# A gather-bound recommendation MLP: 16 tiles and a table scan, or 17 tiles of falling height without the scan

## The chip, the cores and the metric

The kernel runs on one core of a Trainium2 chip. The metric is device time in microseconds of one execution; lower is better. A profiled execution gives a span (first to last instruction of the program), which is a little shorter than the device time.

## The reference

2048 samples. For each, 28 rows of 64 float32 are looked up (one by user id, one by item id, 26 by the sparse features, each from a table of its own), laid side by side (1792 values), and sent through a two-layer network.

```python
ue = user_emb[user_ids]
ie = item_emb[item_ids]
se = jax.vmap(lambda t, idx: t[idx], in_axes=(0, 1), out_axes=1)(sparse_tables, sparse_features)
se = se.reshape(se.shape[0], -1)
concat = jnp.concatenate([ue, ie, se], axis=-1)
h = jax.nn.relu(concat @ W1 + b1)        # W1: 1792 x 128
raw = h @ W2 + b2                        # W2: 128 x 1
return jax.nn.sigmoid(raw)
```

The user and item tables have 125000 rows, a sparse table 12500.

## The kernel before

**Tiles.** 2048 samples are 16 tiles of 128 samples, one sample to a partition. Two tiles (slots `s` = 0 and 1) make a step; there are 8 steps. Each slot has one buffer `x[s]` of 128 x 1792.

**Gathers (POOL, GpSimd, L202 to L227).** For a tile, GpSimd issues one indirect DMA for each looked-up row: 128 row numbers, one in each partition, fetch 128 rows of 256 bytes into 64 columns of `x[s]` (L216). A tile of the first two steps takes 28 gathers. The later 12 tiles leave out the last two fields (26 gathers), except that slot 1 still gathers the last field (27), because the scan below makes three of the four (field, slot) blocks. That is 4 x 28 + 6 x 26 + 6 x 27 = 430 gathers. They stand in two loops whose body is one step (L222, L225).

**The scan (L252 to L277, L298 to L309, L439 to L450).** The last two tables are read whole into SBUF (SP, L190 to L196), split by ScalarE and VectorE into three bf16 parts (`high_mid`, `low`), and for each later step VectorE makes 100 masks that TensorE multiplies with the table, which picks the wanted rows for three blocks of 128 samples into `picked_ps`.

**Row numbers (VectorE, L279 to L291).** All ids are loaded by three DMAs (L183, L330, L331). `table_rows` wraps and clamps them in three instructions; tiles 0 and 1 go straight to `rows[s]`, the other 14 in one go to `later_rows`, from which ScalarE copies the next tile's numbers (L362).

**Network (TensorE, ScalarE, VectorE).** A tile's 14 chunks of 128 features go in groups of 4, 4, 4, 1 and, where gathered, 1. `turn` (L417) waits for a group's gathers and transposes its chunks into PSUM, ScalarE moves them to SBUF (L357), `multiply` (L431) adds them to `h_ps[s]`. `head` (VectorE, L245) applies the relu, weighs by W2 and sums; after the last tile one sigmoid (L402) and one store (L199) of all 2048 scores end the program.

**Order.** Each engine runs its instructions in the order of the code; semaphores tie the engines together. GpSimd waits only for row numbers (`rows_ready`, L213).

Of the kernel before, what the change touches and what calls it, by code (L numbers as in the profile page):

```python
# [5 lines left out]
ALU = mybir.AluOpType  # L22
ACT = mybir.ActivationFunctionType
F32 = mybir.dt.float32
BF16 = mybir.dt.bfloat16
# [3 lines left out]
P = 128  # L29
SLOTS = 2  # L30
AHEAD = 2
DMA_INC = 16
GATHERED = [(0, 4), (4, 8), (8, 12), (12, 13)]
FULL = GATHERED + [(13, 14)]
FIRST_SCANNED = 2
SCANNED = 2
BLOCKS = [(0, 0), (0, 1), (1, 0)]
REACH = 100
MASKS = 10
AT_ONCE = 5  # L40
PIECE = 5
LOADED = 2
SPREAD = 112


def rec_mlp(nc, user_ids, item_ids, sparse_ids, user_emb, item_emb, sparse_tables, W1, b1, W2, b2,
# [6 lines left out]
    tiles = B // P  # L53
    steps = tiles // SLOTS
    chunks = features // P
    per_chunk = P // emb
    first_scanned_field = fields - SCANNED
    holders = sparse_vocab // REACH
    scans = steps - FIRST_SCANNED
    width = len(BLOCKS) * P  # L60

    table_cols = [(P * BLOCKS.index((a, 0)), P * sum(t == a for t, _ in BLOCKS)) for a in range(SCANNED)]
    block_cols = [[(a, P * n) for n, (a, slot) in enumerate(BLOCKS) if slot == s] for s in range(SLOTS)]
    rounds = REACH // MASKS
    pieces = SCANNED * REACH // PIECE
    loads = pieces // LOADED
    cols = PIECE * emb
    later_tiles = tiles - SLOTS
    assert item_emb.shape == user_emb.shape and features == (fields + 2) * emb
    assert tiles * P == B and steps * SLOTS == tiles and hidden == P and SCANNED == per_chunk == 2  # L70
    assert GATHERED[-1][1] == chunks - 1 and FULL[-1][1] == chunks
    assert holders * REACH == sparse_vocab and holders <= P and rounds * MASKS == REACH <= 256

    sparse_rows = sparse_tables.rearrange("f v e -> (f v) e")
    widest = max(b - a for a, b in FULL)

    def groups_of(i):
        return FULL if isinstance(i, int) and i < FIRST_SCANNED else GATHERED

    def half(i, s):  # L80

        return groups_of(i) is GATHERED and (SCANNED - 1, s) not in BLOCKS

    def group_base(i):

        if isinstance(i, int) and i < FIRST_SCANNED:
            return i * (SLOTS * len(FULL))
        return i * (SLOTS * len(GATHERED)) + FIRST_SCANNED * SLOTS * (len(FULL) - len(GATHERED))

    def rounds_after(i):  # L90

        tile = [1, 1, 1, 1, 1] if groups_of(i) is FULL else [2, 1, 1, 1]
        assert SLOTS * sum(tile) == rounds
        return tile

    with ExitStack() as ctx:  # L96
# [11 lines left out]
        scan_ids = sb("scan_ids", [1, scans * width], I32)  # L108
        scan_ids_f = sb("scan_ids_f", [1, scans * width])
        wrap = sb("wrap", [P, fields + 2])  # L110
        wrap_later = sb("wrap_later", [P, later_tiles, fields + 2])
        later_rows = sb("later_rows", [P, later_tiles, fields + 2])
        rows = [sb(f"rows{s}", [P, fields + 2], U32) for s in range(SLOTS)]
        warm = sb("warm", [1, 1])
        w1 = sb("w1", [P, chunks, hidden])
        w1_scan = sb("w1_scan", [P, SCANNED, hidden])
# [5 lines left out]
        numbers = sb("numbers", [P, REACH + 1])  # L122
        x = [sb(f"x{s}", [P, features]) for s in range(SLOTS)]
# [4 lines left out]
        loaded_rows = [sb(f"loaded_rows{k}", [holders, LOADED * cols]) for k in range(2)]  # L128

        high_mid = sb("high_mid", [holders, SCANNED * REACH, 2 * emb], BF16)  # L130
        low = sb("low", [holders, SCANNED * REACH, 2 * emb], BF16)
        zeros = sb("zeros", [holders, width], BF16)
        wanted = sb("wanted", [holders, width])
        reach_of = sb("reach_of", [holders, width], BF16)
        mask = [sb(f"mask{k}", [holders, width], BF16) for k in range(MASKS)]
        picked = sb("picked", [P, width])

        xt_ps = [psum(f"xt_ps{k}", [P, widest * P]) for k in range(2)]
        h_ps = [psum(f"h_ps{s}", [P, 512]) for s in range(SLOTS)]
        split_ps = [psum(f"split_ps{k}", [P, 512]) for k in range(2)]  # L140
        spread_ps = split_ps[0]
        reach_of_ps = psum("reach_of_ps", [P, 512])
        picked_ps = psum("picked_ps", [P, 512])
        reach_words = reach_of_ps.bitcast(U32)[:holders, :width // 2]
        reach_ps = reach_of_ps.bitcast(BF16)[:holders, :width]

        pair_loaded = sem("pair_loaded")
        fields_loaded = sem("fields_loaded")
        scan_ids_loaded = sem("scan_ids_loaded")
        scan_ids_ready = sem("scan_ids_ready")  # L150
        index_step = sem("index_step")
        rows_ready = sem("rows_ready")
        later_rows_ready = sem("later_rows_ready")
        weights_loaded = sem("weights_loaded")
        scan_loaded = sem("scan_loaded")
        head_loaded = sem("head_loaded")
        ones_ready = sem("ones_ready")
        zeros_ready = sem("zeros_ready")
        gathered = [[sem(f"gathered_{s}_{g}") for g in range(len(FULL))] for s in range(SLOTS)]
# [5 lines left out]
        rows_in = [sem(f"rows_in_{k}") for k in range(2)]  # L165
        loads_used = sem("loads_used")
        split_in = sem("split_in")
        split_step = sem("split_step")
        split_done = sem("split_done")
        ids_spread = sem("ids_spread")  # L170
        reach_step = sem("reach_step")
        mask_ready = sem("mask_ready")
        mask_used = sem("mask_used")
        picked_ready = sem("picked_ready")
        picked_moved = sem("picked_moved")
# [5 lines left out]
        @block.sync  # L181
        def _(sp):
            sp.dma_start(pair_ids[:, 0, :], user_ids.rearrange("(p t) -> p t", p=P)).then_inc(pair_loaded, DMA_INC)  # L183
            sp.dma_start(eye[:], ident).then_inc(weights_loaded, DMA_INC)
            sp.dma_start(b1_row[:], b1.rearrange("(a n) -> a n", a=1)).then_inc(weights_loaded, DMA_INC)
            sp.dma_start(w1[:], W1.rearrange("(c p) n -> p c n", p=P)).then_inc(weights_loaded, DMA_INC)

            for a in range(SCANNED):
                table = sparse_tables[first_scanned_field + a].rearrange("(p r) e -> p (r e)", r=REACH)
                with sp.Fori(0, loads // (2 * SCANNED)) as r:  # L190
                    for k in range(2):
                        part = table[:, bass.ds(r * (2 * LOADED * cols) + k * LOADED * cols, LOADED * cols)]

                        sp.wait_ge(loads_used, r * 2 + (a * loads // SCANNED + k + 1))
                        sp.dma_start(loaded_rows[k][:SPREAD, :], part[:SPREAD]).then_inc(rows_in[k], DMA_INC)
                        sp.dma_start(loaded_rows[k][SPREAD:, :], part[SPREAD:]).then_inc(rows_in[k], DMA_INC)  # L196

            sp.wait_ge(y_ready, 1)
            sp.dma_start(out.rearrange("(p t) a -> p (t a)", p=P), y[:]).then_inc(stored, DMA_INC)  # L199
            sp.wait_ge(stored, DMA_INC)  # L200

        @block.gpsimd  # L202
        def _(pool):
            def gather_tile(i, s, groups, last_field):
                parts = [range(first * per_chunk, last * per_chunk) for first, last in groups]
                if last_field:
                    parts.append([fields + 1])
                for g, part in enumerate(parts):
                    for f in part:
                        if f in (0, 2):  # L210


                            pool.wait_ge(rows_ready, i * (2 * SLOTS) + (2 * s + 1 + f // 2))  # L213
                            pool.nop(nofuse=True)  # L214
                        table = (user_emb, item_emb)[f] if f < 2 else sparse_rows
                        nc.gpsimd.indirect_dma_start(  # L216
                            out=x[s][:, f * emb:(f + 1) * emb], out_offset=None, in_=table,
                            in_offset=bass.IndirectOffsetOnAxis(ap=rows[s][:, f:f + 1], axis=0),
                            element_offset=max(f - 2, 0) * sparse_vocab * emb,
                        ).then_inc(gathered[s][g], DMA_INC)  # L220

            with pool.Fori(0, FIRST_SCANNED) as i:  # L222
                for s in range(SLOTS):
                    gather_tile(i, s, FULL, False)
            with pool.Fori(FIRST_SCANNED, steps) as i:  # L225
                for s in range(SLOTS):
                    gather_tile(i, s, GATHERED, half(i, s))  # L227

        @block.vector
        def _(dve):  # L230

            def table_rows(ids, w, to, size, counter, n, done):
                nc.vector.tensor_scalar(w, ids, 0.0, float(size), ALU.is_lt, ALU.mult).then_inc(counter, 1)
                dve.wait_ge(counter, n + 1)
# [32 lines left out]
            def masks(u):  # L267
                n = u * 5
                with dve.Fori(0, rounds) as j:
                    for k in range(MASKS):  # L270
                        if k == 0:
                            dve.wait_ge(reach_step, n + 5)
# [267 lines left out]
```

## Time and profile before

| | |
|---|---|
| device time, median of 2 runs | 551.0 us (550.92 to 551.08) |
| span of the profiled execution | 548.5 us |
| difference between that span and the median (outside the program's instructions) | 2.5 us |
| POOL busy | 406.1 us (74%), 430 of its 434 instructions are gathers |
| TensorE busy | 385.4 us (70%) |
| VectorE busy | 288.2 us (53%) |
| ScalarE busy | 76.7 us (14%) |

The profiled execution's own device time is not listed; its span is, and the 2.5 us beside it is taken as fixed. Idle time ended by "issue" is time in which the engine waited for nothing that the profile shows. Busy time of GpSimd is rough.

### The profile page before, as it was taken

The numbers are of one execution on the slowest core, as the hardware profiler recorded it, in microseconds if no ns is written. First come the engines' busy times: TensorE is split into PE (matmuls) and PEld (weight loads), VectorE is DVE, ScalarE is ACT, GpSimd is POOL, SyncE is SP. The second block draws the span as 40 slices with busy tenths as digits, with TensorE's granted clock in tenths as the row PEclk, the third lists the DMA queues.
The fourth block names the chain that finished last, engine by engine and source line by source line (L and its number), as shares of the span: only waits on it lengthen the run. The fifth ranks groups of instructions, "written<-read, shape, count | busy, mean of one in ns | idle before, by whom it ended". The sixth has DMA issues, their size and how long they took to land.

```text
span 548.5 us, 10904 instructions
## 1 busy us (share of the span) xinstructions
PE 385.4 (70%) x3146; PEld 316.5 (58%) x3146; DVE 288.2 (53%) x803; ACT 76.7 (14%) x192; POOL 406.1 (74%) x434
## 2 busy tenths in 40 slices
PE   0342331898699799797979979699796979952443
PEld 0231320696667668586767857578585866842232
DVE  6558887786286457463673635646365563600000
ACT  2245554000010001000010100101001000100000
POOL 5777777777777777777777777777777777777773
PEclk9999999999799999797997979989797897975555
DMA  7445554333333333233323333333233333333331
GB/s 170 72 73 121 119 120 73 29 27 27 28 28 28 27 26 28 26 26 26 26 26 26 27 26 27 26 26 26 25 27 28 25 28 27 28 26 26 28 26 16
DMA packets 20141, 22.25 MB, mean 41 GB/s; under 512 B 8310, under 2 KB 10743, under 8 KB 20123
## 3 DMA queue, kind: packets, MB, share of 16 engines
q0 software_dynamic: 13760, 14.12, 31.0%
q1 hardware_dynamic: 5322, 7.40, 4.6%
q10 hardware_dynamic: 1042, 0.48, 0.4%
q8 instruction: 13, 0.21, 0.1%
q14 instruction: 4, 0.03, 0.0%
HBM read 21.96 MB, written 0.01 MB: 40 GB/s over the span
## 4 chain that ended last, share of the span: by engine, by line
POOL 72%; issue 25%; DMA 1%; PE 1%; POOLq 1%; ACT 0%; DVE 0%; ACTq 0%; DVEq 0%
POOL x L216 72%; DMA x<-L_rec_sparse_tables_dram,rows 1%; DMA field_ids<-n_r_sparse_features_dram 1%; PE h_ps L431 1%; PE xt_ps L417 0%; POOLq L96 0%; POOLq L225 0%; ACT xt L357 0%; PE h_ps L435 0%; POOLq L213 0%; POOLq L214 0%; ACTq L330 0%; ACT y L402 0%; DVE weighed L245 0%; ACT xt L356 0%
## 5 line engine op out<-in xcount | busy, mean ns | idle before, releaser
L216 POOL DMA_INDIRECT x<-L_rec_sparse_tables_dram,rows x398 | 375.6, 944 | 121.3 <-issue 121.3
L276 DVE TENSOR_SCALAR mask<-reach_of_ps,numbers 125x384 bf16<-125x384 bf16 x600 | 203.2, 410 | 157.9 <-PE picked_ps L446 156.5
L446 PE MATMUL picked_ps<-mask,high_mid 125*128 125x256 bf16 (+1 forms) x1200 | 214.2, 261 | 4.6 <-issue 1.0
L446 PE MATMUL picked_ps<-mask,low 125*128 125x256 bf16 (+1 forms) x1200 | 209.6, 258 | 0.0
L417 PE MATMUL xt_ps<-eye,x 128*128 128x128 f32 x212 | 46.6, 344 | 114.4 <-DMA x<-L_rec_sparse_tables_dram,rows 114.3
L446 PEld LDWEIGHTS picked_ps<-mask,high_mid 125*128 125x128 bf16 (+1 forms) x1200 | 104.9, 103 | 32.3 <-issue 17.9
L446 PEld LDWEIGHTS picked_ps<-mask,low 125*128 125x128 bf16 (+1 forms) x1200 | 102.5, 103 | 11.6
L417 PEld LDWEIGHTS xt_ps<-eye,x 128*128 128x128 f32 x212 | 30.1, 172 | 125.0 <-DMA x<-L_rec_sparse_tables_dram,rows 123.2
L431 PE MATMUL h_ps<-w,xt 128*128 128x128 f32 x424 | 76.0, 326 | 31.4 <-ACT xt L357 30.3
L357 ACT COPY xt<-xt_ps 128x512 f32<-128x512 f32 (+1 forms) x68 | 33.3, 490 | 393.9 <-PE xt_ps L417 393.0
L431 PEld LDWEIGHTS h_ps<-w,xt 128*128 128x128 f32 x424 | 63.7, 226 | 39.5 <-ACT xt L357 36.5
L245 DVE SCALAR_TENSOR_TENSOR weighed<-h_ps,w_all 128x128 f32<-128x128 f32 x16 | 4.6, 290 | 70.0 <-PE h_ps L435 40.2
L305 DVE TENSOR_TENSOR split_ps<-split_ps,high_mid 125x320 f32<-125x320 f32 x40 | 19.8, 495 | 11.3 <-ACT split_ps L372 10.9
L307 DVE CAST high_mid<-split_ps 125x320 f32 x40 | 19.7, 492 | 5.9 <-DVE split_ps L305 0.2
L309 DVE TENSOR_TENSOR low<-split_ps,high_mid 125x320 f32 x40 | 19.7, 492 | 4.9
L216 POOL DMA_INDIRECT x<-in_L_rec_user_emb_dram,rows x16 | 15.2, 952 | 8.3 <-issue 4.6
L372 ACT COPY split_ps<-loaded_rows 125x320 f32<-125x320 f32 x40 | 17.2, 429 | 18.9 <-DVE low L309 18.5
L369 ACT CAST high_mid<-loaded_rows 125x320 bf16<-125x320 f32 x40 | 18.2, 456 | 5.1 <-DMA loaded_rows<-L_rec_sparse_tables_dram 4.5
L216 POOL DMA_INDIRECT x<-in_L_rec_item_emb_dram,rows x16 | 15.1, 944 | 4.9 <-issue 4.9
L469 PE MATMUL h_ps<-b_row,ones_row 1*128 1x128 f32 x32 | 11.7, 463 | 1.5 <-DVE weighed L245 1.5
L454 PE MATMUL split_ps<-scan_ids_f,ones_row 1*128 (+1 forms) x12 | 6.2, 596 | 8.7 <-DVE low L309 8.7
L472 PE MATMUL h_ps<-w_scan,picked 128*128 128x128 f32 x36 | 11.6, 457 | 0.0
(41 smaller groups left out, 70.0 us busy)
## 6 DMA issues: line engine op xcount, KB each, us to landing
x<-L_rec_sparse_tables_dram,rows POOLq DMA_INDIRECT x398, 3.3
loaded_rows<-L_rec_sparse_tables_dram SPq DMA_DIRECT2D x20, 280.0 KB
w<-in_L_rec_W_dram SPq DMA_DIRECT2D x1, 896.0 KB
loaded_rows<-L_rec_sparse_tables_dram SPq DMA_DIRECT2D x20, 32.5 KB
x<-in_L_rec_user_emb_dram,rows POOLq DMA_INDIRECT x16
x<-in_L_rec_item_emb_dram,rows POOLq DMA_INDIRECT x16
field_ids<-n_r_sparse_features_dram ACTq DMA_DIRECT2D x1, 208.0 KB, 3.0
w_scan<-in_L_rec_W_dram ACTq DMA_DIRECT2D x4, 32.0 KB
```

Of the source, the lines that this page charges most:

```text
L216: nc.gpsimd.indirect_dma_start(out=x[s][:, f * emb:(f + 1) * emb], out_offset=None, in_=table, in_offset=bass.IndirectOffsetOnAxis(ap=rows ...
L276: nc.vector.tensor_scalar(mask[k][:], reach_ps, numbers[:holders, bass.ds(j * MASKS + k, 1)], None, ALU.is_equal).then_inc(mask_ready, 1)
L305: nc.vector.tensor_tensor(rest, rest, high_mid[:, here, :emb], ALU.subtract).then_inc(split_step, 1)
L307: nc.vector.tensor_copy(high_mid[:, here, emb:], rest).then_inc(split_step, 1)
L309: nc.vector.tensor_tensor(low[:, here, :emb], rest, high_mid[:, here, emb:], ALU.subtract).then_inc(split_done, 1)
L357: nc.scalar.copy(xt[n % 2][:, :size], xt_ps[n % 2][:, :size]).then_inc(moved, 1)
L369: nc.scalar.copy(high_mid[:, m * PIECE:(m + 1) * PIECE, :emb], piece)
L372: nc.scalar.copy(split_ps[m % 2][:holders, :cols].rearrange("p (r e) -> p r e", e=emb), piece).then_inc(split_in, 1)
L417: mm = nc.tensor.transpose(xt_ps[n % 2][:, (c - first) * P:(c - first + 1) * P], x[s][:, c * P:(c + 1) * P], eye[:])
L431: mm = nc.tensor.matmul(h_ps[s][:, :hidden], xt[n % 2][:, (c - first) * P:(c - first + 1) * P], w1[:, c, :], start=False, stop=(c == group ...
L446: mm = nc.tensor.matmul(picked_ps[:, at:at + size], part[:, bass.ds(j * MASKS + (a * REACH + k), 1), :].rearrange("p r e -> p (r e)"), mas ...
L469: nc.tensor.matmul(h_ps[s][:, :hidden], ones_row[:], b1_row[:], start=True, stop=False)
```

## The change

The scan and all that serves it go: the table load, the split, the masks, their matmuls, `picked`. All 28 rows of every sample are gathered. The samples are cut into 17 tiles whose heights are 128, 127, 126 and so on down to 114, then 121 and 112; every instruction of a tile, its 28 gathers too, is as high as its tile. That makes 17 x 28 = 476 gathers, in straight code without loops. Each tile has its own `x`, its own semaphores and its own three id loads (two on SP of 4 bytes to a partition, one on ACT of 104 bytes to a partition). GpSimd waits for both halves of a tile's row numbers before the tile's first gather. TensorE transposes one group ahead of its multiplication. Every tile has its own sigmoid and its own store.

```diff
-GATHERED = [(0, 4), (4, 8), (8, 12), (12, 13)]
-FULL = GATHERED + [(13, 14)]
+GROUPS = [(0, 4), (4, 8), (8, 12), (12, 13), (13, 14)]
+HEIGHTS = [128, 127, 126, 125, 124, 123, 122, 121, 120, 119, 118, 117, 116, 115, 114, 121, 112]
...
-        x = [sb(f"x{s}", [P, features]) for s in range(SLOTS)]
+        x = [sb(f"x{t}", [P, features]) for t in range(tiles)]
...
         def _(sp):
-            sp.dma_start(pair_ids[:, 0, :], user_ids.rearrange("(p t) -> p t", p=P)).then_inc(pair_loaded, DMA_INC)
+            def ids_of(t):
+                n, at = HEIGHTS[t], begins[t]
+                for i, ids in enumerate((user_ids, item_ids)):
+                    sp.dma_start(pair_ids[:n, i, t:t + 1], ids[at:at + n].rearrange("(p a) -> p a", a=1)).then_inc(ids_loaded[t], DMA_INC)
+
+            ids_of(0)
...
+            for t in range(1, tiles):
+                ids_of(t)
+            for t in range(tiles):
+                sp.wait_ge(y_ready, t + 1)
+                sp.dma_start(out[begins[t]:begins[t] + HEIGHTS[t], :], y[:HEIGHTS[t], t:t + 1]).then_inc(stored, DMA_INC)
...
         def _(pool):
+            for t in range(tiles):
+                pool.wait_ge(rows_ready, 2 * (t + 1))
+                for g, (first, last) in enumerate(GROUPS):
+                    for f in range(first * per_chunk, last * per_chunk):
+                        n = HEIGHTS[t]
                         table = (user_emb, item_emb)[f] if f < 2 else sparse_rows
                         nc.gpsimd.indirect_dma_start(
-                            out=x[s][:, f * emb:(f + 1) * emb], out_offset=None, in_=table,
-                            in_offset=bass.IndirectOffsetOnAxis(ap=rows[s][:, f:f + 1], axis=0),
+                            out=x[t][:n, f * emb:(f + 1) * emb], out_offset=None, in_=table,
+                            in_offset=bass.IndirectOffsetOnAxis(ap=rows[:n, t, f:f + 1], axis=0),
                             element_offset=max(f - 2, 0) * sparse_vocab * emb,
-                        ).then_inc(gathered[s][g], DMA_INC)
-
-            with pool.Fori(0, FIRST_SCANNED) as i:
-                for s in range(SLOTS):
-                    gather_tile(i, s, FULL, False)
-            with pool.Fori(FIRST_SCANNED, steps) as i:
-                for s in range(SLOTS):
-                    gather_tile(i, s, GATHERED, half(i, s))
+                        ).then_inc(gathered[t][g], DMA_INC)
...
         def _(dve):
+            for t in range(tiles):
+                n = HEIGHTS[t]
+                dve.wait_ge(ids_loaded[t], 3 * DMA_INC)
+                table_rows(pair_ids[:n, :, t], wrap[:n, t, 0:2], rows[:n, t, 0:2], vocab, 4 * t)
+                table_rows(field_ids[:n, t, :], wrap[:n, t, 2:], rows[:n, t, 2:], sparse_vocab, 4 * t + 2)
+            nc.vector.memset(ones_row[:], 1.0).then_inc(ones_ready, 1)
...
         def _(pe):
             pe.wait_ge(weights_loaded, 3 * DMA_INC)
             pe.wait_ge(ones_ready, 1)
+            steps = [(t, g) for t in range(tiles) for g in range(groups)]
+            turn(*steps[0])
+            for now, then in zip(steps, steps[1:]):
+                turn(*then)
+                multiply(*now)
+            multiply(*steps[-1])
```

**GpSimd's queue.** First the two loop bodies of before (a step with 28 and 28 gathers, run twice; a step with 26 and 27, run six times), then the end of the queue now. A row is an instruction or a run of equal ones; `128x64` is partitions by elements.

```order
L216 DMA x<-in_L_rec_user_emb_dram,rows 128x64
L216 DMA x<-in_L_rec_item_emb_dram,rows 128x64
L213 REGISTER_ALU
L216 DMA x<-in_L_rec_sparse_tables_dram,rows 128x64 x24
L213 REGISTER_ALU
L216 DMA x<-in_L_rec_user_emb_dram,rows 128x64
L216 DMA x<-in_L_rec_item_emb_dram,rows 128x64
L213 REGISTER_ALU
L216 DMA x<-in_L_rec_sparse_tables_dram,rows 128x64 x25
L225 REGISTER_ALU
L225 COMPARE_AND_BRANCH
```

```order
L117 DMA x<-in_L_rec_user_emb_dram,rows 114x64
L117 DMA x<-in_L_rec_item_emb_dram,rows 114x64
L117 DMA x<-in_L_rec_sparse_tables_dram,rows 114x64 x26
L117 DMA x<-in_L_rec_user_emb_dram,rows 121x64
L117 DMA x<-in_L_rec_item_emb_dram,rows 121x64
L117 DMA x<-in_L_rec_sparse_tables_dram,rows 121x64 x26
L117 DMA x<-in_L_rec_user_emb_dram,rows 112x64
L117 DMA x<-in_L_rec_item_emb_dram,rows 112x64
L117 DMA x<-in_L_rec_sparse_tables_dram,rows 112x64 x26
```

The queue now holds nothing but gathers, 28 to a tile, with no register or branch instruction between them.

**VectorE's queue, about `ones_row`.** Before, `ones_row` (which TensorE's first instruction waits for) is set after the row numbers of all tiles in six groups of three; now the row numbers of each tile are made on their own, the last tile's are shown, and the heads follow.

```order
L233 TENSOR_SCALAR wrap_later<-field_ids 128x14x26
L235 TENSOR_TENSOR wrap_later<-wrap_later,field_ids 128x14x26
L237 TENSOR_SCALAR later_rows<-wrap_later 128x14x26
L292 MEMSET ones_row 1x128
L295 MEMSET zeros 125x192
L296 MEMSET low 125x200x32
```

```order
L127 TENSOR_SCALAR wrap<-field_ids 112x26
L129 TENSOR_TENSOR wrap<-wrap,field_ids 112x26
L131 TENSOR_SCALAR rows<-wrap 112x26
L138 MEMSET ones_row 1x128
L146 SCALAR_TENSOR_TENSOR weighed,raw<-h_ps,w_all 128x128
L146 SCALAR_TENSOR_TENSOR weighed,raw<-h_ps,w_all 127x128
```

Seventeen times six instructions, each tile's behind a wait for its ids, now stand ahead of `ones_row` and of the first head.

**TensorE's queue at the end.** The last instructions of before, then of now.

```order
L417 MATMUL xt_ps<-eye,x 128x128 x4
L431 MATMUL h_ps<-w,xt 128x128 x4
L417 MATMUL xt_ps<-eye,x 128x128
L420 MATMUL xt_ps<-eye,x 64x128
L431 MATMUL h_ps<-w,xt 128x128
L435 MATMUL h_ps<-w_scan,xt 128x128
```

```order
L195 MATMUL xt_ps<-eye,x 128x112
L208 MATMUL h_ps<-w,xt 112x128 x4
L195 MATMUL xt_ps<-eye,x 128x112
L208 MATMUL h_ps<-w,xt 112x128 x2
```

The transposition of the last chunk now stands behind the multiplication of the third group, and one transposition and two multiplications remain behind the last gather.

## Rows read from the trace of the kernel before

**Rows 1.** The page: span, GpSimd's busy time, the chain that ended last.

```profile
span 548.5 us, 10904 instructions
...
PE 385.4 (70%) x3146; PEld 316.5 (58%) x3146; DVE 288.2 (53%) x803; ACT 76.7 (14%) x192; POOL 406.1 (74%) x434
...
POOL 72%; issue 25%; DMA 1%; PE 1%; POOLq 1%; ACT 0%; DVE 0%; ACTq 0%; DVEq 0%
```

**Rows 2.** Source line L216: ns min/median/max, first and last start; landing.

```profile
L216 POOL DMA_INDIRECT x<-L_rec_sparse_tables_dram,rows x398: 940/944/987, 6.9 to 539.9; - x199
...
DMA to landing us min/median/max: 2.3/3.3/3.9
```

**Rows 3.** Timeline, first 14 us: start, duration, instruction, idle before and its releaser.

```profile
3.15 0.17 DVE L237 TENSOR_SCALAR rows<-wrap 128x2 uint32<-128x2 f32 x1
...
4.22 1.08 POOL L216 DMA_INDIRECT x<-in_L_rec_user_emb_dram,rows  x1 [3.77 <-DVE rows L237]
4.23 0.20 DVE L233 TENSOR_SCALAR wrap<-field_ids 128x26 f32<-128x26 int32 x1 [0.91 <-DMA field_ids<-n_r_sparse_features_dram]
...
4.68 0.18 DVE L237 TENSOR_SCALAR rows<-wrap 128x26 uint32<-128x26 f32 x1
...
5.60 0.94 POOL L216 DMA_INDIRECT x<-in_L_rec_item_emb_dram,rows  x1 [0.30 <-issue]
...
9.89 5.39 DVE L296 MEMSET low<- 125x6400 uint32 x1 [1.28 <-issue]
10.64 0.94 POOL L216 DMA_INDIRECT x<-L_rec_sparse_tables_dram,rows  x1 [0.30 <-issue]
```

**Rows 4.** Timeline of the end: the last gather, and TensorE behind one group.

```profile
539.59 1.12 PE L417 MATMUL xt_ps<-eye,x 128*128 128x128 f32 x4 [7.00 <-DMA x<-L_rec_sparse_tables_dram,rows]
539.95 0.94 POOL L216 DMA_INDIRECT x<-L_rec_sparse_tables_dram,rows  x1 [0.30 <-issue]
...
541.38 2.08 PE L431 MATMUL h_ps<-w,xt 128*128 128x128 f32 x8 [0.67 <-ACT xt L357]
...
543.25 0.42 PE L417 MATMUL xt_ps<-eye,x 128*128 128x128 f32 x1
...
544.40 0.80 PE L431 MATMUL h_ps<-w,xt 128*128 128x128 f32 x2 [0.51 <-ACT xt L357]
...
546.35 0.31 ACT L402 ACTIVATE y<-raw,b_all 128x16 f32<-128x16 f32 x1 [2.01 <-DVE weighed L245]
```

**Rows 5.** Busy time by stretch: PE, PEld, DVE, ACT, POOL; clock, DMA share, GB/s.

```profile
192.00:258.00 66.00, 56.53 (x492) 46.19 (x490) 36.60 (x109) 5.08 (x14) 49.85 (x54) 0.91 0.32 27
...
500.00:526.00 26.00, 8.58 (x32) 6.53 (x31) 0.30 (x2) 1.44 (x3) 19.82 (x21) 0.50 0.34 27
```

**Rows 6.** DMA queues of the page (q0 GpSimd, q1 SP, q10 ACT): packets, MB, share.

```profile
q0 software_dynamic: 13760, 14.12, 31.0%
q1 hardware_dynamic: 5322, 7.40, 4.6%
q10 hardware_dynamic: 1042, 0.48, 0.4%
```

**Rows 7.** SP's DMA issues in the timeline: 1 row, 112 rows, 13 rows.

```profile
0.75 0.41 SPq L183 DMA_DIRECT2D pair_ids<-in_r_user_ids_dram  x1
...
1.71 0.33 SPq L185 DMA_DIRECT2D b_row<-in_L_rec_b_dram  x1
...
19.88 0.32 SPq L195 DMA_DIRECT2D loaded_rows<-L_rec_sparse_tables_dram  x1
20.38 0.32 SPq L196 DMA_DIRECT2D loaded_rows<-L_rec_sparse_tables_dram  x1
```

**Rows 8.** Tile `pair_ids`: issue to landing of the id loads.

```profile
DMA to landing us min/median/max: 1.7/1.8/2.0
```

**Rows 9.** Groups of instructions by shape: TensorE's transpositions and multiplications.

```profile
L431 PE MATMUL h_ps<-w,xt 128*128 128x128 f32 x424 | 76.0, 326 | 31.4 <-ACT xt L357 30.3
...
L417 PE MATMUL xt_ps<-eye,x 128*128 128x128 f32 x212 | 46.6, 344 | 114.4 <-DMA x<-L_rec_sparse_tables_dram,rows 114.3
```

More of the change, by code:

```diff
@@ L52, in rec_mlp @@
     features, hidden = W1.shape
-    tiles = B // P
-    steps = tiles // SLOTS
+    tiles = len(HEIGHTS)
+    begins = [sum(HEIGHTS[:t]) for t in range(tiles)]
     chunks = features // P
     per_chunk = P // emb
[L57 to L72, printed above, removed]
-    sparse_rows = sparse_tables.rearrange("f v e -> (f v) e")
[L75 to L94, printed above, removed]
+    columns = fields + 2
+    widest = max(b - a for a, b in GROUPS)
+    groups = len(GROUPS)
+    assert item_emb.shape == user_emb.shape and features == columns * emb
+    assert sum(HEIGHTS) == B and max(HEIGHTS) <= P and hidden == P and GROUPS[-1][1] == chunks
+    sparse_rows = sparse_tables.rearrange("f v e -> (f v) e")
     with ExitStack() as ctx:
@@ L107, in rec_mlp @@
         field_ids = sb("field_ids", [P, tiles, fields], I32)
[L108 to L113, printed above, removed]
+        wrap = sb("wrap", [P, tiles, columns])
+        rows = sb("rows", [P, tiles, columns], U32)
         warm = sb("warm", [1, 1])
         w1 = sb("w1", [P, chunks, hidden])
-        w1_scan = sb("w1_scan", [P, SCANNED, hidden])
         b1_row = sb("b1_row", [1, hidden])
@@ L203, in _ @@
         def _(pool):
[L204 to L214, printed above, removed]
+            for t in range(tiles):
[3 more added lines that the diff above has]
+                        n = HEIGHTS[t]
@@ L267, in masks @@
[L267 to L272, printed above, removed]
-                        if k % AT_ONCE == 0:
-                            dve.wait_ge(mask_used, u * REACH + (j * MASKS + (k + AT_ONCE)))
-                        nc.vector.tensor_scalar(mask[k][:], reach_ps, numbers[:holders, bass.ds(j * MASKS + k, 1)], None,
-                                                ALU.is_equal).then_inc(mask_ready, 1)
@@ L311, in _, with table_rows @@
[L311 to L326 removed]
+            def table_rows(ids, w, to, size, n):
+                nc.vector.tensor_scalar(w, ids, 0.0, float(size), ALU.is_lt, ALU.mult).then_inc(index_step, 1)
+                dve.wait_ge(index_step, n + 1)
+                nc.vector.tensor_tensor(w, w, ids, ALU.add).then_inc(index_step, 1)
+                dve.wait_ge(index_step, n + 2)
+                nc.vector.tensor_scalar(to, w, 0.0, float(size - 1), ALU.max, ALU.min).then_inc(rows_ready, 1)
@@ new lines, in _ @@
+            for t in range(tiles):
[4 more added lines that the diff above has]
+            nc.vector.memset(ones_row[:], 1.0).then_inc(ones_ready, 1)
+            dve.wait_ge(head_loaded, 2 * DMA_INC)
+            for t in range(tiles):
+                dve.wait_ge(multiplied, (t + 1) * groups)
+                if t > 0:
+                    dve.wait_ge(raw_ready, t)
+                nc.vector.scalar_tensor_tensor(
+                    out=weighed[:HEIGHTS[t], :], in0=h_ps[t % 2][:HEIGHTS[t], :hidden], scalar=0.0,
+                    in1=w2_all[:HEIGHTS[t], :], op0=ALU.max, op1=ALU.mult,
+                    accum_out=raw[:HEIGHTS[t], t:t + 1]).then_inc(raw_ready, 1)
@@ L347, in move @@
-            def move(i, s, g):
-                first, last = groups_of(i)[g]
-                n = s * len(groups_of(i)) + g
-                size = (last - first) * P
-                act.wait_ge(turned, group_base(i) + (n + 1))
-                act.wait_ge(multiplied, group_base(i) + (n + 1))
-                if half(i, s) and g == len(GATHERED) - 1:
-                    nc.scalar.copy(xt[n % 2][:emb, size:size + P], xt_ps[n % 2][:emb, size:size + P])
-                nc.scalar.copy(xt[n % 2][:, :size], xt_ps[n % 2][:, :size]).then_inc(moved, 1)
@@ L378, in step @@
-            def step(i, scan):
-                for s in range(SLOTS):
-                    for g in range(len(groups_of(i))):
-                        move(i, s, g)
-                        if isinstance(i, int) and i == 0:
-                            for m in range(split_per_group):
-                                split_piece((s * len(FULL) + g) * split_per_group + m)
-                    if not (isinstance(i, int) and i == steps - 1):
-                        next_rows(i, s)
-                if scan is not None:
-                    act.wait_ge(picked_ready, scan + 1)
-                    nc.scalar.copy(picked[:], picked_ps[:, :width]).then_inc(picked_moved, 1)
@@ L392, in _ @@
-            split_per_group = pieces // (SLOTS * len(FULL))
-            act.wait_ge(later_rows_ready, 2)
-            step(0, None)
-            step(1, 0)
-            with act.Fori(FIRST_SCANNED, steps - 1) as i:
-                step(i, i - 1)
-            step(steps - 1, None)
-            act.wait_ge(head_loaded, 2 * DMA_INC)
-            act.wait_ge(raw_ready, tiles + AHEAD)
-            nc.scalar.activation(y[:], raw[:], ACT.Sigmoid, bias=b2_all[:, 0:1]).then_inc(y_ready, 1)
+            for t in range(2, tiles):
+                fields_of(t)
@@ new lines, in _, with score @@
+            act.wait_ge(head_loaded, 2 * DMA_INC)
+            def score(t):
+                act.wait_ge(raw_ready, t + 1)
+                nc.scalar.activation(y[:HEIGHTS[t], t:t + 1], raw[:HEIGHTS[t], t:t + 1], ACT.Sigmoid,
+                                     bias=b2_all[:HEIGHTS[t], 0:1]).then_inc(y_ready, 1)
+            for t in range(tiles):
+                for g, (first, last) in enumerate(GROUPS):
+                    n = t * groups + g
+                    act.wait_ge(turned, n + 1)
+                    if n >= 2:
+                        act.wait_ge(multiplied, n - 1)
+                    to, of = (b[n % 2][:].rearrange("p (c q) -> p c q", q=P)[:, :last - first, :HEIGHTS[t]] for b in (xt, xt_ps))
+                    nc.scalar.copy(to, of).then_inc(moved, 1)
+                    if g == 1 and t > 0:
+                        score(t - 1)
@@ new lines, in turn @@
+            def turn(t, g):
+                first, last = GROUPS[g]
+                n = t * groups + g
+                pe.wait_ge(gathered[t][g], (last - first) * per_chunk * DMA_INC)
+                if n >= 2:
+                    pe.wait_ge(moved, n - 1)
+                for c in range(first, last):
+                    mm = nc.tensor.transpose(xt_ps[n % 2][:, (c - first) * P:(c - first) * P + HEIGHTS[t]],
+                                             x[t][:HEIGHTS[t], c * P:(c + 1) * P], eye[:HEIGHTS[t], :HEIGHTS[t]])
+                mm.then_inc(turned, 1)
@@ new lines, in multiply @@
+            def multiply(t, g):
+                first, last = GROUPS[g]
+                n = t * groups + g
+                if g == 0:
+                    if t >= 2:
+                        pe.wait_ge(raw_ready, t - 1)
+                    nc.tensor.matmul(h_ps[t % 2][:HEIGHTS[t], :hidden], ones_row[:, :HEIGHTS[t]], b1_row[:], start=True, stop=False)
+                pe.wait_ge(moved, n + 1)
+                for c in range(first, last):
+                    mm = nc.tensor.matmul(h_ps[t % 2][:HEIGHTS[t], :hidden], xt[n % 2][:, (c - first) * P:(c - first) * P + HEIGHTS[t]],
+                                          w1[:, c, :], start=False, stop=(c == chunks - 1))
+                mm.then_inc(multiplied, 1)
```

238 lines of the change are left out of this document (12 added, 226 removed).

## The prediction

> **What bounds the kernel now.** I read the page's chain first: GpSimd's own time is 72% of it and "issue" between its instructions another 25%; GpSimd is the engine to look at although TensorE and VectorE are busy for 70% and 53% [rows 1]. Then line L216: the gathers of the sparse tables, 398 of 430, take 940 to 987 ns with a median of 944, from the start to the end of the program [rows 2]. Nothing varies. The second gather starts at 5.60 us [rows 3], the 430th at 539.95 us [rows 4], so the pace is (539.95 - 5.60) / 428 = 1.2485 us: 0.944 us that show as busy and 0.30 us that show as "issue". Even where a loop ends this pace holds, so the branches lie beneath it.
>
> Three parts make the span: 4.22 us to the first gather, the gathers at their pace, and 548.5 - 539.95 = 8.55 us from the start of the last gather to the end. Beside the span 2.5 us go to the median of 551.0. So the question is what a gather of 112 to 127 rows costs on GpSimd, and no row of this trace has one: all are 128 high.
>
> **What goes away.** The scan's 2400 matmuls, 600 masks and table loads are off the chain. Does their work slow the gathers? In 192 to 258 us VectorE is busy for 36.60 of 66 us, and 54 gathers take 49.85 us, 0.923 us of busy time a start; in 500 to 526 us VectorE is busy for 0.30 us, and 21 gathers take 19.82 us, 0.944 [rows 5] (the small difference is a gather cut by the edge of a stretch: 66 / 1.2485 is 52.9). A VectorE memset of 5.39 us at 9.89 us lies over gathers that still take 0.94 us [rows 3]. The scan's removal is worth 0 on the path; its cover, GpSimd's pace, stays. The Trainium skill, page "SBUF — State Buffer", section "🔬 SBUF: two separate sides", says that a VectorE operation in a two-port mode keeps GpSimd from writing its descriptors. By that rule taking VectorE's work away could quicken the gathers; the rows show no such wait here, so the sum takes nothing for it.
>
> **What is added on the path.**
>
> Gathers: 17 x 28 = 476 instead of 430, 46 more. At an unchanged pace 46 x 1.2485 = +57.4 us. The cost by height has two ends from the rows: all of the pace is fixed (594.3 us for 476), or all of it goes with the rows. The heights sum to 2048, so 28 x 2048 = 57,344 rows at 1.2485 / 128 = 9.75 ns are 559.3 us, 35.0 us less. The nearest rows for a DMA's cost by its height are SP's issues: 1 row 0.33 us, 112 rows 0.32, 13 rows 0.32 [rows 7]. They are another queue, but they don't move with height, so I take the fixed end and keep -35 us for the range.
>
> Start: the user ids go out at 0.75 us with 0.41 us of issue [rows 7], the item ids behind them at about 1.2 on the same queue; landing takes up to 2.0 us [rows 8], so 3.2 us. Then two groups of three VectorE instructions at 0.63 us (4.23 to 4.86) make 4.5 us, and the first gather starts 0.9 us behind its row numbers (3.32 to 4.22) [rows 3]: 5.3 instead of 4.22, +1.1 us, since GpSimd now waits for both halves.
>
> End: behind the last gather's start come 3.3 us of landing [rows 2], one transposition 0.42, the multiplication of the fourth group 0.80 with ScalarE's copy beneath it, that of the fifth 0.80, some 0.4 for the head, and 2.15 from the sigmoid's start to the end [rows 4]: 7.9 instead of 8.55, -0.6 us. The multiplication of the third group (2.08 us) stands before the last transposition, and fits into the 2.5 us between the 474th and the 476th gather.
>
> Sum: 57.4 + 1.1 - 0.6 = +57.9 us, so 551.0 + 57.9 = **609 us**, a span of about 606.4.
>
> **What costs nothing, and its cover.** Ids: 51 small loads instead of 3. Each row of them is at least one DMA packet; the page's queues give 0.4% of 16 x 548.5 us over 1042 packets, 34 ns, and 4.6% over 5322, 76 ns [rows 6]. If all 3 x 127 rows of tile 1 went through one DMA engine they would take 13 to 29 us behind some 9 us of W1, while GpSimd needs them 28 gathers after 5.3 us, at 40 us. Should that cover fail, some 10 us are lost once; I add them to the upper end. VectorE makes the row numbers of all tiles before `ones_row` and before any head, so TensorE starts late: one engine that carried every odd load (3 x 495 rows by the shares below) would take 50 to 113 us. Nobody loses by that: each tile has its own `x`, so GpSimd waits for no buffer, and TensorE needs 14 x (46.6 + 76.0) / 212 = 8.1 us a tile [rows 9], or 14 x (1.12 + 2.08) / 4 = 11.2 us at the pace of the end [rows 4], against 35.0 us of gathers a tile; it has caught up within a few tiles. The 17 sigmoids and stores lie beneath gathers but for the last.
>
> This case holds from 574 us (all cost by rows) to 619 us (late ids).
>
> **The rivals.** All three turn on how a gather is spread over the 16 DMA engines. Today's gather makes 13760 / 430 = 32 packets and 32.8 KB [rows 6], which fits 16 engines with 8 rows and one completion each. On SP's queue a load of 13 rows seems to use 13 engines: taking away one packet for each row and 16 completions for each other wide load, 5322 packets leave 580 for the 20 pairs of 112 and 13 rows, 29 a pair, 16 + 13. If a gather too uses as many engines as divide its height, the 17 heights use 16, 1, 14, 5, 4, 3, 2, 11, 15, 7, 2, 13, 4, 5, 6, 11 and 16 engines, 135 in all instead of 17 x 16 = 272, with 495 rows on the fullest engine instead of 136. The Trainium skill, page "DMA: Bandwidth & Descriptors", section "🔬 Why a DMA increments its semaphore by 16 and not by 1", states this rule (the largest number up to 16 that divides the slowest dimension, 127 partitions on one engine) for both kinds of queue, and for GpSimd's has the engines taken in turn. The rows of SP's queue agree; for a gather no row here tells.
>
> *A, GpSimd's time goes with the engines used: faster.* Over 28 gathers a tile 28 x 137 = 3836 engine shares are saved. A share is at most 1.2485 us / 16 = 78 ns, which would save 299 us (310 us); at half, 150 us (459 us). It decides from 57.9 / 3836 = 15 ns a share: above it the kernel is faster than before, from 18 ns by over 2%. For it: writing to 16 engines must be some part of the 1.25 us. Against it: SP's issues take the same for 1, 13 and 16 engines [rows 7].
>
> *B, GpSimd writes to all engines in step, one row each, so its time goes with the rows on the fullest engine: far slower.* 28 x (495 - 136) = 10,052 more steps at 0 to 156 ns (1.2485 / 8). The nearest row is the DMA engines' own pace: 31.0% of 16 x 548.5 us over 430 x 128 rows is 49 ns a row [rows 6], which gives +496 us, 1105 us; 23 ns would give 840. Against it stand the same issues of SP.
>
> *C, the gathers begin at the same engine each time, and that engine becomes the bound.* From tile 1 on it carries 487 rows x 28 x 49.4 ns = 674 us from 40 us on, against 35 us of issue a tile; its backlog never clears, and with the end of 7 us the time is about 721 us. If the engines are taken in turn, as the page has it, each has 6.3 us of work in 20 us, and C is nothing but a longer landing.
>
> **How the numbers follow.** The unchanged pace 0.45, A 0.28, B 0.16, C 0.11. The likeliest gives 609 us. The range 450 to 840 us takes in all of the first (574 to 619) and of C, some six tenths of A (shares up to 41 ns of 78, since some of the pace is surely fixed), and the cheap third of B, which leaves about 2 in 10 outside. Faster by over 2% (below 540 us) needs A at 18 ns or more: three quarters of it, 0.21. Within 2%, about what a measurement of this kernel can tell from no change, is A between 12 and 18 ns: 0.03. All else is slower by over 2%: 0.76.
>
> **What would show it.** In the trace of the changed kernel, line L117 by tile: starts 1.25 us apart in every tile prove the pace unchanged; 944 ns in the tiles of 128 and 112 and less between them is A; a tile of 127 rows that takes far more than its neighbours of 128 and 126 is B; an even pace with landings that grow to tens of us is C. The first gather should start near 5.3 us, the last near 599 us, and TensorE should first run late and then wait for gathers. The forecast is wrong if a gather's time on GpSimd depends on its height in any way stronger than in proportion.

## The result and the profile after

The changed kernel takes 764.49 us (764.39 to 764.59, 2 runs) against 551.0: 1.388 times as long, 95% interval 1.384 to 1.392. The forecast of 609 us had the sign and the engine right, the size wrong: +213 us instead of +58.

The page of the changed kernel, to set beside [rows 1] and [rows 6]: span; busy time; the chain; GpSimd's queue with packets, MB and share.

```profile
span 762.6 us, 2499 instructions
...
PE 176.6 (23%) x748; PEld 149.3 (20%) x748; DVE 23.7 (3%) x137; ACT 42.4 (6%) x104; POOL 592.1 (78%) x480
...
q0 software_dynamic: 24640, 15.37, 23.4%
...
POOL 77%; issue 20%; DMA 1%; PE 1%; DVE 0%; POOLq 0%; ACT 0%; SPq 0%; DVEq 0%
```

GpSimd bounds the kernel still (77% of the chain, and 20% between its instructions); no other engine is busy for more than 23%. Line L117, which answers to [rows 2], shows that its instructions are no longer alike (ns min/median/max, first and last start), and how long their data take to land:

```profile
L117 POOL DMA_INDIRECT x<-L_rec_sparse_tables_dram,rows x442: 918/1113/2547, 7.5 to 751.3; - x148
...
DMA to landing us min/median/max: 2.3/3.5/8.7
```

The timeline of GpSimd, which answers to [rows 3] and [rows 4]: the first gather and the last of the tile of 128 rows; the first, and the seventh to ninth, of 127; the first of the tiles of 126, 125, 124, 123, 122, the first tile of 121, and 120 rows; the third and the last of 112 (start, duration, instruction, idle before it):

```profile
4.87 1.10 POOL L117 DMA_INDIRECT x<-in_L_rec_user_emb_dram,rows  x1 [4.42 <-DVE rows L131]
...
38.73 0.94 POOL L117 DMA_INDIRECT x<-L_rec_sparse_tables_dram,rows  x1 [0.30 <-issue]
39.98 2.55 POOL L117 DMA_INDIRECT x<-in_L_rec_user_emb_dram,rows  x1 [0.31 <-issue]
...
57.07 2.55 POOL L117 DMA_INDIRECT x<-L_rec_sparse_tables_dram,rows  x1 [0.30 <-issue]
63.81 2.54 POOL L117 DMA_INDIRECT x<-L_rec_sparse_tables_dram,rows  x1 [4.20 <-issue]
66.66 2.54 POOL L117 DMA_INDIRECT x<-L_rec_sparse_tables_dram,rows  x1 [0.31 <-issue]
...
130.43 0.97 POOL L117 DMA_INDIRECT x<-in_L_rec_user_emb_dram,rows  x1 [0.30 <-issue]
...
166.33 1.19 POOL L117 DMA_INDIRECT x<-in_L_rec_user_emb_dram,rows  x1 [0.30 <-issue]
...
208.21 1.28 POOL L117 DMA_INDIRECT x<-in_L_rec_user_emb_dram,rows  x1 [0.30 <-issue]
...
252.62 1.40 POOL L117 DMA_INDIRECT x<-in_L_rec_user_emb_dram,rows  x1 [0.30 <-issue]
...
300.46 1.66 POOL L117 DMA_INDIRECT x<-in_L_rec_user_emb_dram,rows  x1 [0.30 <-issue]
...
355.44 1.00 POOL L117 DMA_INDIRECT x<-in_L_rec_user_emb_dram,rows  x1 [0.30 <-issue]
...
392.11 0.98 POOL L117 DMA_INDIRECT x<-in_L_rec_user_emb_dram,rows  x1 [0.31 <-issue]
...
720.60 0.92 POOL L117 DMA_INDIRECT x<-L_rec_sparse_tables_dram,rows  x1 [0.30 <-issue]
751.32 0.92 POOL L117 DMA_INDIRECT x<-L_rec_sparse_tables_dram,rows  x1 [0.30 <-issue]
```

Read the durations against the share s, the rows on the fullest engine when a gather uses the largest number of engines up to 16 that divides its height. Heights 128, 127, 126, 125, 124, 123, 122 have s = 8, 127, 9, 25, 31, 41, 61 and take 0.944, 2.54, 0.98, 1.19, 1.28, 1.40, 1.66 us, in this order. From 126 to 127 rows the cost rises by 1.57 us for 118 more rows of share: 13.3 ns a row, the same slope as from 125 to 122 (0.47 us for 36, 13.1 ns). So the cost follows the divisor, not the height: 126 rows on 14 engines cost nearly what 128 on 16 do.

Why do 16 engines in parallel cost GpSimd by the longest share? The page's packets bear on it. Call one row to be moved an entry, and the last entry of a gather on an engine, which counts up the semaphore, its completion. Let a packet hold up to 16 entries (16 rows of 256 bytes), and let **every** engine get s entries and a completion for each gather, those without rows empty ones of 4 bytes. Over the 17 heights, one gather of each needs 38 packets an engine, with 17 completions 55, so 55 x 16 x 28 = 24,640 packets: exactly the row above. The bytes agree: 57,344 rows are 14.68 MB, the empty entries 0.66, the completions 0.03, together 15.37. If only the engines with rows got entries it would be 12,964 packets. So GpSimd fills the queues of all 16 engines to the same length and pads those that have nothing to move. That its time goes with this length is what the durations show; whether it writes one entry for 16 engines at a time or 16 one by one, no run separates.

The sum against the forecast, from the profiled execution: first gather at 4.87 instead of 5.3 us (-0.4); first to last gather's start 746.45 instead of 593.3, which is 609 less the other terms (+153.1); from there to the end 11.3 instead of 7.9 (+3.4); beside the span 1.9 instead of 2.5 (-0.6): +155.5, which is 764.5 - 609. The 153.1 are 10,052 more steps at 13.3 ns, 133.7 us; some 0.02 us for each of the 420 gathers of less than 16 engines (most at 120 rows: 0.98 on 15 engines, where 128 on 16 take 0.944, both with s = 8), 8.4 us; and three gaps in the tile of 127, 4.20, 3.89 and 3.57 us instead of 0.30 each, 10.8 us.

### The profile page after: what moved, and what is told of

Its sections match the earlier page's. It is cut to its first block, busy times and chain, and to the rows that moved or that the text cites. A ratio compares the mean times of both kernels' runs of the same rounds, so it can differ in the third digit from the quotient of the medians.

```text
span 762.6 us, 2499 instructions
## 1 busy us (share of the span) xinstructions
PE 176.6 (23%) x748; PEld 149.3 (20%) x748; DVE 23.7 (3%) x137; ACT 42.4 (6%) x104; POOL 592.1 (78%) x480
## 3 DMA queue, kind: packets, MB, share of 16 engines
q0 software_dynamic: 24640, 15.37, 23.4%
## 4 chain that ended last, share of the span: by engine, by line
POOL 77%; issue 20%; DMA 1%; PE 1%; DVE 0%; POOLq 0%; ACT 0%; SPq 0%; DVEq 0%
POOL x L117 77%; PE h_ps L208 1%; DMA x<-L_rec_sparse_tables_dram,rows 0%; DMA pair_ids<-in_r_item_ids_dram 0%; PE xt_ps L195 0%; POOLq L45 0%; SPq L96 0%; DVE wrap L129 0%; DVE rows L131 0%; ACT y L170 0%; DVE weighed L146 0%; DVE wrap L127 0%; ACT xt L181 0%; DVEq L45 0%
## 5 line engine op out<-in xcount | busy, mean ns | idle before, releaser
L117 POOL DMA_INDIRECT x<-L_rec_sparse_tables_dram,rows x442 | 549.3, 1243 | 145.5 <-issue 145.5
L195 PE MATMUL xt_ps<-eye,x 121*128 121x121 f32 (+15 forms) x238 | 67.5, 417 | 578.5 <-DMA x<-L_rec_sparse_tables_dram,rows 545.0
L195 PEld LDWEIGHTS xt_ps<-eye,x 121*128 121x128 f32 (+15 forms) x238 | 42.1, 214 | 596.2 <-DMA x<-L_rec_sparse_tables_dram,rows 562.9
L208 PE MATMUL h_ps<-w,xt 128*121 128x128 f32 (+15 forms) x476 | 115.4, 409 | 0.1
L208 PEld LDWEIGHTS h_ps<-w,xt 128*121 128x121 f32 (+15 forms) x476 | 105.0, 311 | 4.3 <-ACT xt L181 4.3
L181 ACT COPY xt<-xt_ps 128x512 f32<-128x512 f32 (+31 forms) x85 | 37.5, 441 | 709.6 <-PE xt_ps L195 709.6
L117 POOL DMA_INDIRECT x<-in_L_rec_user_emb_dram,rows x17 | 21.3, 1251 | 9.3 <-issue 4.9
L117 POOL DMA_INDIRECT x<-in_L_rec_item_emb_dram,rows x17 | 21.3, 1252 | 5.2 <-issue 5.2
L205 PE MATMUL h_ps<-b_row,ones_row 1*121 1x128 f32 (+15 forms) x34 | 13.2, 490 | 0.0
L205 PEld LDWEIGHTS h_ps<-b_row,ones_row 1*121 1x121 f32 (+15 forms) x34 | 8.1, 296 | 5.2 <-issue 5.2
```

The source lines that it names most:

```text
L117: nc.gpsimd.indirect_dma_start(out=x[t][:n, f * emb:(f + 1) * emb], out_offset=None, in_=table, in_offset=bass.IndirectOffsetOnAxis(ap=row ...
L181: nc.scalar.copy(to, of).then_inc(moved, 1)
L195: mm = nc.tensor.transpose(xt_ps[n % 2][:, (c - first) * P:(c - first) * P + HEIGHTS[t]], x[t][:HEIGHTS[t], c * P:(c + 1) * P], eye[:HEIGH ...
L205: nc.tensor.matmul(h_ps[t % 2][:HEIGHTS[t], :hidden], ones_row[:, :HEIGHTS[t]], b1_row[:], start=True, stop=False)
L208: mm = nc.tensor.matmul(h_ps[t % 2][:HEIGHTS[t], :hidden], xt[n % 2][:, (c - first) * P:(c - first) * P + HEIGHTS[t]], w1[:, c, :], start= ...
```

## The experiments

The theory, called *lockstep*: a gather's time on GpSimd goes with s, not with height, tiles, bytes or the DMA engines' work. Rivals: the *tiles* (17 small ones with their ids and stores), the *height* as such, and *drain* (GpSimd is held back by DMA engines that carry too many rows). Each experiment is an edit of the changed kernel, run once; the kernel before ran beside each, at 550.9 to 551.7 us.

**Gathers back to 128 rows, all else kept.**

```diff
-                        n = HEIGHTS[t]
+                        n = P
...
+            nc.vector.memset(rows[:], 0).then_inc(rows_zeroed, 1)
+            dve.wait_ge(rows_zeroed, 1)
```

> The same 17 tiles, ids, transpositions and stores, but every gather is 128 rows high; the rows beyond a tile's height are fetched with row number 0 and used by nobody (one VectorE memset of the row numbers at the start is added). Lockstep (a gather's time on GpSimd goes with its rows on the fullest DMA engine, the height over its largest divisor up to 16, 13.3 ns each): all gathers back to 0.944 us, 476 x 1.2485 us, about 611 us, no gap in the second tile. Tiles (the 17 small tiles with their id loads, stores and late TensorE cost the time, not the gathers): stays near 764 us.

611.14 us. The gathers of its trace (line L118 there) are alike again, first and last start as forecast for an unchanged pace:

```profile
L118 POOL DMA_INDIRECT x<-L_rec_sparse_tables_dram,rows x442: 940/944/953, 7.6 to 598.0; - x148
```

Fetching 128 - h rows that nobody uses saves 153 us. The tiles are out: with their ids, stores and transpositions unchanged, the time is what 476 equal gathers give.

**Sixteen tiles of 128.**

```diff
-HEIGHTS = [128, 127, 126, 125, 124, 123, 122, 121, 120, 119, 118, 117, 116, 115, 114, 121, 112]
+HEIGHTS = [128] * 16
```

> HEIGHTS is 16 times 128: no scan, no odd height, 448 gathers. Lockstep: 448 x 1.2485 us and 17 us around them, about 576 us, so slower than before by 4 to 5%. If a scan on the other engines had slowed GpSimd before, the gathers would now be quicker than 1.2485 us apart and the time under 565 us. Tiles (id loads and stores per tile cost the path): well over 580 us.

578.25 us, 5% over before. The scan's absence brings nothing to GpSimd's gathers:

```profile
L117 POOL DMA_INDIRECT x<-L_rec_sparse_tables_dram,rows x416 | 392.5, 943 | 126.8 <-issue 126.8
```

943 ns on the mean with VectorE all but idle, against 944 beside the scan's masks. Without the scan, and with no odd height, 448 gathers still cost more than the 430 of before.

**Seventeen tiles, all heights multiples of 16.**

```diff
+HEIGHTS = [128] * 14 + [112] * 2 + [32]
```

> 17 tiles of 14 x 128, 2 x 112 and 32 rows: as many gathers as the changed kernel, every height a multiple of 16. Lockstep: 0.944, 0.93 and 0.865 us busy (8, 7 and 2 rows to an engine), about 608 us. Height (a gather's time goes in proportion to its rows): 0.944, 0.826 and 0.236 us, about 582 us. Short (any gather under 128 rows takes a slower way): the tiles of 112 and 32 rows above 0.944 us.

607.99 us. Gathers of 112 and of 32 rows in its timeline:

```profile
528.89 0.92 POOL L117 DMA_INDIRECT x<-in_L_rec_user_emb_dram,rows  x1 [0.30 <-issue]
...
566.83 0.87 POOL L117 DMA_INDIRECT x<-L_rec_sparse_tables_dram,rows  x1 [0.30 <-issue]
```

32 rows cost 0.87 us where proportion to height would give 0.24: some 0.84 us of a gather, and the 0.30 behind it, are fixed. Height in proportion is out, short is out too (0.92 and 0.87 us lie below 0.944), and 476 gathers with short shares cost what the forecast had said of the changed kernel.

**Half as many bytes.** The same heights.

```diff
-    sparse_rows = sparse_tables.rearrange("f v e -> (f v) e")
+    sparse_rows = sparse_tables.rearrange("f v (h e) -> (f v h) e", h=2)
...
-                            out=x[t][:n, f * emb:(f + 1) * emb], out_offset=None, in_=table,
+                            out=x[t][:n, f * emb:f * emb + half], out_offset=None, in_=table,
```

> The changed kernel's heights, but each gathered row has 32 instead of 64 values (a half of each row is fetched by the same row number from tables seen as rows of 32, the other half of x is zero; the output is another). Each DMA engine has half the bytes to move. Lockstep: GpSimd's times stay as they are, 2.54 us in the tile of 127 and 1.66 in that of 122, near 764 us; the three gaps of about 4 us in the tile of 127 get shorter if they are a wait for the DMA engines. Drain (GpSimd is held back by how fast one DMA engine works off its share): 2.54 us falls by 0.3 us or more, 1.66 too, near 720 us.

764.23 us. The tiles of 127 and 122 rows stay as they were:

```profile
54.87 2.54 POOL L121 DMA_INDIRECT x<-L_rec_sparse_tables_dram,rows  x1 [0.31 <-issue]
...
303.96 1.65 POOL L121 DMA_INDIRECT x<-L_rec_sparse_tables_dram,rows  x1 [0.30 <-issue]
```

The run did not lighten the DMA engines' work as it was meant to. The bytes fell by half, but in the tile of 127 rows the engines were busier: their share of the stretch (the number before the last) is 0.28 in the changed kernel and 0.36 here.

```profile
39.98:130.43 90.45, 12.48 (x56) 10.56 (x55) 0.30 (x2) 2.74 (x7) 71.16 (x29) 0.52 0.28 12
```

```profile
40.62:129.97 89.35, 18.27 (x83) 15.93 (x83) 15.74 (x45) 4.49 (x10) 71.15 (x28) 0.68 0.36 8
```

GpSimd's 2.54 us stayed all the same, which speaks against drain, if not by the way that was planned. The trace of the changed kernel says it more plainly. The first gather of 127 rows, behind a tile of 128, takes 2.55 us at once, as the seventh does; the next starts 2.85 us behind it, while its data take 5.4 us to land, so GpSimd does not wait for them; and the DMA engines are idle for most of that tile. The landing of the first six gathers of 127 rows in the changed kernel:

```profile
DMA to landing us min/median/max: 5.4/5.4/5.5
```

The packets agree with the account above: 32 half rows to a packet give 40 x 16 x 28 = 17,920, the number on this run's page. The gaps were 3.65, 3.48 and 3.46 us: a little shorter, so they do not go with the bytes in proportion.

**A survey of 23 heights.**

```diff
+HEIGHTS = [128, 127, 112, 113, 96, 109, 80, 107, 64, 103, 48, 101, 32, 97, 16, 89, 83, 79, 73, 100, 99, 98, 94]
```

> 23 tiles: 128, 127, 112, 113, 96, 109, 80, 107, 64, 103, 48, 101, 32, 97, 16, 89, 83, 79, 73, 100, 99, 98, 94 rows (644 gathers). Lockstep, fitted on the changed kernel as 0.838 us + 13.3 ns a row on the fullest engine, 0.018 us more where fewer than 16 engines share: 96 rows 0.918, 64 rows 0.891, 16 rows 0.851, 113 rows 2.35, 97 rows 2.14, 73 rows 1.82, 98 rows (14 engines, 7 rows) 0.949, 94 rows (2 engines, 47 rows) 1.48 us. 1185 us of gathers, 1202 us with 17 us around them. Height: 73 rows would be quicker than 112. Gaps: if GpSimd stops whenever it has written 1024 entries for an engine in tiles of one engine, about 30 gaps of some 3.5 us more, up to 1310 us; if the gaps belonged to the tile of 127 alone, 1212 us.

1236.17 us. Rows of its timeline for 112 rows and the first of 113, for 109 about a gap, then for 16, 73, 98 and 94 rows:

```profile
164.64 0.93 POOL L117 DMA_INDIRECT x<-L_rec_sparse_tables_dram,rows  x1 [0.30 <-issue]
165.87 2.37 POOL L117 DMA_INDIRECT x<-in_L_rec_user_emb_dram,rows  x1 [0.30 <-issue]
...
307.61 2.30 POOL L117 DMA_INDIRECT x<-L_rec_sparse_tables_dram,rows  x1 [0.30 <-issue]
311.11 2.30 POOL L117 DMA_INDIRECT x<-L_rec_sparse_tables_dram,rows  x1 [1.21 <-issue]
...
786.48 0.84 POOL L117 DMA_INDIRECT x<-L_rec_sparse_tables_dram,rows  x1 [0.30 <-issue]
...
1009.75 1.82 POOL L117 DMA_INDIRECT x<-L_rec_sparse_tables_dram,rows  x1 [0.30 <-issue]
...
1140.88 0.96 POOL L117 DMA_INDIRECT x<-L_rec_sparse_tables_dram,rows  x1 [0.30 <-issue]
...
1175.84 1.47 POOL L117 DMA_INDIRECT x<-L_rec_sparse_tables_dram,rows  x1 [0.30 <-issue]
```

The medians of all 23 heights lie within 0.02 us of the fitted line, though 20 of them were new to it, and the page's 49,280 packets are again what the account gives (110 x 16 x 28). 73 rows (one engine) cost twice what 112 rows cost on 16; 94 rows cost 1.47 us and 98 rows 0.96. The gaps came in the tiles of 127, 113, 109, 107 and 103 rows, three each, 33 us in all beyond the usual 0.30 (1202 + 33 = 1235), and in none of 101 or fewer: neither of the two guesses on gaps was right.

**The gaps: 127 rows in 16 tiles, with 8, 4 and 14 gathers to a semaphore.** The first run changes the heights alone, the second and the third also the groups (the third also widens the buffers of the transposed chunks).

```diff
+HEIGHTS = [127] * 16 + [16]
...
+GROUPS = [(0, 2), (2, 4), (4, 6), (6, 8), (8, 10), (10, 12), (12, 14)]
...
+GROUPS = [(0, 7), (7, 14)]
```

> 16 tiles of 127 rows and one of 16: the suspected cost in 16 tiles instead of one. Lockstep: 448 gathers at 2.54 + 0.30 us and 28 at 0.85 + 0.30 us, 1306 us, with 17 us around them 1323 us. Gaps: one of about 3.5 us after every eighth gather (8 x 128 entries are 1024), 56 of them, about 1520 us; if the gaps came only from the step from a tile of 128 to one of 127, 1335 us. One engine (all the odd gathers begin at the same DMA engine): landings that grow to hundreds of us, 448 x 127 x 49 ns, over 2700 us.

> The kernel of 16 x 127 and 16 rows with its gathers in seven groups of 4 to a semaphore instead of three of 8 and two of 2; TensorE transposes by these groups. In the kernel with groups of 8 each tile of 127 showed a gap of about 4 us behind its 7th, 15th and 23rd gather, and none in the 12 gathers from there to the next tile's 7th. Semaphore (GpSimd pauses when too many gathers of one semaphore are under way): no gaps, about 1323 us. Entries (it pauses after so many entries for an engine, whoever waits for them): as many gaps as before, three to a tile, about 1500 us. Lockstep alone says 2.54 us a gather in either case.

> The same kernel with two groups of 14 gathers to a semaphore. Semaphore: a gap behind the 7th or 8th gather of each group or more, at other places than with groups of 8, about 1450 to 1520 us. Entries: gaps in the same number as with groups of 8, about 1500 us, and in the same places as with groups of 4. Lockstep alone: 2.54 us a gather.

1503.73, 1326.63 and 1562.46 us. GpSimd's idle time before gathers in the waits of the three traces, with 8, 4 and 14 to a semaphore (us in total, times, longest):

```profile
POOL x L117 <- issue: 322.7, 475, 6.5
```

```profile
POOL x L117 <- issue: 144.9, 475, 0.5
```

```profile
POOL x L117 <- issue: 373.4, 475, 6.9
```

475 times 0.30 us is 143 us. With 4 gathers to a semaphore no idle time is longer than 0.5 us, and the time is within 4 us of lockstep's 1323; with 8 there are three to a tile, behind the 7th, 15th and 23rd gather; with 14 there are four, behind the 7th, 14th, 21st and 28th. The guess of one after every eighth gather was wrong (48 gaps, not 56). The heights and the gathers are the same in the three runs, and GpSimd waits for nothing of TensorE, so how many gathers share a semaphore decides on the gaps. A reading that fits all places: GpSimd has room for 1020 to 1023 entries an engine, and gets back the room of a semaphore's gathers only when all that it has issued on it are in. Seven gathers of 127 + 1 entries are 896, and the eighth would make 1024; of 113 + 1 the ninth would be the first too many (1026), and the gap stands behind the 8th; of 110, 108 and 104 entries the tenth, and the gap stands behind the 9th; of 102 ten still fit (1020), and no gap came. In the changed kernel the gather of 57.07 us landed after 6.0 us, and the next started at 63.81. No run measured the room by itself, so this stays a reading.

No run here points to a version faster than the kernel before: 430 gathers at 1.2485 us are fewer than any of these had, and padding or sixteens only bring the pace back to that.

## Why the prediction was wrong

**The bound and the start.** GpSimd was and stayed the bound, as forecast; 46 more gathers at 1.2485 us are 57.4 us, and the runs with 128 rows confirm this term (611.14 us against 609 forecast for an unchanged pace, with the changed kernel's own end). The first gather came 0.4 us earlier than forecast: the row numbers were ready at 4.59 us, near the 4.5 of the forecast, but GpSimd started 0.28 us behind them, not 0.9.

**The step that failed** is the cost of a gather by its height: "they don't move with height, so I take the fixed end". The rows it rested on [rows 7] are issues of another engine, and they neither excluded nor priced what GpSimd does. The term was -35 to 0 us; it measured +142 (133.7 by the rows on the fullest engine, 8.4 for gathers on fewer than 16), and the gaps, of which the forecast had no term, another 11. In the place of a fixed cost the runs show 0.84 us and 13.3 ns for each row on the fullest engine.

**The rivals.** B was the mechanism: time by the rows on the fullest engine, 10,052 more steps, and its sign came (2.54 us at 127 rows, 0.944 and 0.98 at 128 and 126). The prediction gave it 0.16. Its price was mis-sized too: 49 ns, from the DMA engines' pace, and 13.3 measured, which is why B's 1105 us lay 341 above the result, where 609 lay 155 below. So the prediction named the mechanism, but held it unlikely and priced it too high. 13.3 ns lies in the "0 to 156" that the text gave. A is refuted: 15 engines instead of 16 at the same share cost 0.03 us more, not less. C is refuted too: landings took at most 8.7 us ([rows 2] 3.9) and did not grow along the program.

**The divisor.** The rows show a gather's cost fall from 2.37 us at 113 rows to 0.93 at 112. The Trainium skill, page "DMA: Bandwidth & Descriptors", section "🔬 Why a DMA increments its semaphore by 16 and not by 1", has a transfer use the largest number of engines up to 16 that divides its slowest dimension. The traces of two runs agree, the changed kernel's and the survey's: with this divisor the cost at all their 36 heights lies on one line, within 0.02 us. The prediction quoted the rule, saw SP's rows agree [rows 6], and still gave the unchanged pace 0.45. As the rows had it, GpSimd did not wait for VectorE: a gather of the sparse tables takes 944 ns on the mean with the scan and 943 without, so its removal was worth nothing on the path.

**What cost nothing.** The ids came in time (no wait of GpSimd behind the first tile), TensorE started at 33.4 us and had caught up by 42. The end was 3.4 us longer than forecast. From the last gather to the sigmoid it was 1.5 us shorter, but from the sigmoid's start to the end 7.0 us passed, not 2.15: SP waited 6.0 us for the last store of 112 separate values, where before it waited 1.1. In the run whose last store has 32 values that wait was 2.8 us, but SP then waited 4.1 us more (the profile puts it down to TensorE's queue), and the end was no shorter; what sets it was not separated.

## What to carry to other kernels

Before cutting a gather, find the largest divisor of its height up to 16: what GpSimd pays for in these runs is 0.84 us and 0.30 behind it, plus 13.3 ns for each row on the fullest engine, so 127 rows cost 1.6 us more than 128, and where GpSimd bounds the kernel, fetching a few useless rows to come back to 128 was far cheaper than leaving them out (611 against 764 us). More gathers of fewer rows did not pay here, as 1.14 of the 1.25 us of a gather of 128 rows are fixed. For a cost that the trace does not show, a row of another engine is no reason to choose one end; weigh the mechanism that the packet counts allow.

## What the runs showed of the hardware

- In GpSimd's gathers, engines without rows get empty entries: the changed kernel's 24,640 packets come out to the packet, and its 15.37 MB to the last digit. So do the packets of the run with half rows and of the survey.
- GpSimd pauses for 0.8 to 7 us when eight or 14 gathers with 103 or more rows on one engine share a semaphore: at 127 rows 48 such gaps in 1504 us with eight, none with four.
- SP's issues of loads of separate values were not alike in the changed kernel: the two of 127 values took 1.03 and 5.42 us and the first of 126 took 2.19, the others, of 112 to 128 values, 0.29 to 0.56. Why a few took so long stays open.
